# Sparse attention on dense [source, target] fields, two heads to a step

## The diff under test

The fields are built as [source, target] (the roles of the two indices are exchanged in the binning), and 16 steps take two heads each. The empty places are filled by a bf16 product of a scaled identity with a 0/1 mask, added in PSUM behind the scores. The weighing happens in the layout of the scores and gives the row sums beside it; the 128x2 sums are inverted, GpSimd multiplies each row, and only then TensorE transposes the probabilities, which ScalarE copies out of PSUM. The score products of two heads use 64 rows of TensorE each, and their value products 64 columns each. The two count fields are transposed once, for the relational layers. The output projection is made pair by pair. The load of w1 comes later, since its place in the ring now holds probabilities.

```diff
-STEPS = H * NC
-EXP_LAG, VALUE_LAG = 5, 7
-INVERT_LAG = VALUE_LAG + 2 * NC + 1
+PAIRS = H // 2
+STEPS = PAIRS * NC
...
 
-        exps, at = carve(pool_mem, 0, [2, NC, N])
-        probs, at = carve(pool_mem, at, [NC, N])
-        inv_sum, at = carve(pool_mem, at, [N])
-        none_t, none = probs, ring[:, 3, :].rearrange("p (c n) -> p c n", c=NC)
+        exps, at = carve(pool_mem, 0, [H, N])
+        odd_probs, at = carve(pool_mem, at, [2, NC, N])
+        even_probs = ring[:, 1:3, :].rearrange("p e (c n) -> p e c n", c=NC)
...
+        def exps_of(j, e):
+
+            return exps[:, (2 * j + e) % H, :]
+
+        def probs_of(h):
+
+            return (even_probs, odd_probs)[h // 2 % 2][:, h % 2]
+
...
-            sp.wait_ge(slot_mm, NS)
-            sp.dma_start(w1_sb, w1.rearrange("(c p) n -> p c n", p=P)).then_inc(w1_in, 16)
-
-            sp.wait_ge(prob_done, 2 * NC)
+            sp.wait_ge(inverted, NC)
             for c in range(NC):
                 sp.dma_start(w2_sb[:, c], w2[2 * P * c:2 * P * (c + 1), :].rearrange("(k p) n -> p k n", p=P)).then_inc(w2_in, 16)
             for layer, (w_to, root_to, w_done) in enumerate(((w_a, root_a, wa_in), (w_b, root_b, wb_in))):
-                sp.wait_ge(prob_done, (5, 8)[layer] * NC)
+                if layer == 1:
+                    sp.wait_ge(value_mm, PAIRS - 1)
+                    sp.dma_start(w1_sb, w1.rearrange("(c p) n -> p c n", p=P)).then_inc(w1_in, 16)
+                sp.wait_ge(inverted, (3, 4)[layer] * NC)
                 for c in range(NC):
                     for t in range(TYPES):
                         from_rows = w_rows[layer].rearrange("(c s) (q t i) n -> c t (s q) i n", s=2, q=4, t=TYPES)[c, t]
                         sp.dma_start(w_to[:, c, t, :], from_rows).then_inc(w_done, 16)
                 sp.dma_start(root_to, roots[layer].rearrange("(c p) n -> p c n", p=P)).then_inc(w_done, 16)
 
-            sp.wait_ge(head_done, H // 2)
+            sp.wait_ge(value_mm, PAIRS)
             sp.dma_start(gate_rows, gates.unsqueeze(0).to_broadcast([P, 2 * TYPES, C])).then_inc(gates_in, 16)
...
-            for pair in range(H // 2):
-                pool.wait_ge(head_sums, 4 * (pair + 1))
-                pool.tensor_scalar(inv_sum, inv_sum, TINY, None, ALU.max).then_inc(sums_kept, 1)
-                pool.wait_ge(inverted, pair + 1)
-                pool.tensor_tensor(heads_t[:, pair, :], heads_t[:, pair, :], inv_sum, ALU.mult).then_inc(head_done, 1)
+            for j in range(STEPS):
+                pool.wait_ge(inverted, j + 1)
+                for e in range(2):
+                    pool.tensor_scalar(exps_of(j, e), exps_of(j, e), inverse[:, j, e:e + 1], None, ALU.mult).then_inc(normed, 1)
...
+            def counts_turned(t, c):
+
+                act.wait_ge(counts_mm, NC * t + c + 1)
+                act.activation(counts_t[t][:, c, :], ps[:, 4 + c, :], ACT.Copy).then_inc(counts_ev, 1)
+
+            def exponentials(j):
+
+                act.wait_ge(max_ready, j + 1)
+                if j >= H // 2:
+
+                    act.wait_ge(prob_mm, 2 * (j - H // 2 + 1))
+                for e in range(2):
+                    act.activation(exps_of(j, e), ps[:, 2 * (j % 2) + e, :], ACT.Exp, scale=-1.0,
+                                   bias=neg_max[:, j, e:e + 1]).then_inc(exp_done, 1)
+
+            def probs_turned(j):
+
+                pair, r = divmod(j, NC)
+                if pair >= 2 and r == 0:
+
+                    act.wait_ge(value_mm, pair - 1)
+                for e in range(2):
+                    act.wait_ge(prob_mm, 2 * j + e + 1)
+                    act.activation(probs_of(2 * pair + e)[:, :, r * P:(r + 1) * P],
+                                   ps[:, 4 + e, :].rearrange("p (c n) -> p c n", c=NC), ACT.Copy).then_inc(prob_ev, 1)
+
+            def heads_out(pair):
+
+                act.wait_ge(value_mm, pair + 1)
+                act.activation(heads_t[:, pair, :], ps[:, 6 + pair % 2, :], ACT.Copy).then_inc(head_done, 1)
+
+            act.activation(gate[:, 0, 0:1], colv[:, 0:1], ACT.Exp, scale=0.0).then_inc(table_in, 1)
+            for c in range(NC):
+                counts_turned(0, c)
+            for i in range(STEPS + LAG + 1):
+                if i < STEPS:
+                    exponentials(i)
+                if i == 0:
+
+                    act.wait_ge(none_ready, NC)
+                if i < 2:
+                    counts_turned(1, 2 * i)
+                    counts_turned(1, 2 * i + 1)
+                j = i - LAG
+                if j >= NC and j % NC == 0:
+                    heads_out(j // NC - 1)
+                if 0 <= j < STEPS:
+                    probs_turned(j)
...
+            dve.wait_ge(ident_ready, 2)
+            dve.tensor_scalar(no_edge[:, :], ident[:, :], NO_EDGE, None, ALU.mult).then_inc(mask_ready, 1)
...
+            def no_edges(r):
+
+                dve.scalar_tensor_tensor(none[:, r, :], mats[:, r, H, :], -1.0, mats[:, r, H + 1, :],
+                                         ALU.mult, ALU.is_equal).then_inc(none_ready, 1)
+
+            def largest(j):
+
+                bank = 2 * (j % 2)
+                dve.wait_ge(score_mm, j + 1)
+                dve.tensor_reduce(neg_max[:, j, :], ps[:, bank:bank + 2, :], AX, ALU.min).then_inc(max_ready, 1)
+
+            def weigh(j, e):
+
+                pair, r = divmod(j, NC)
+                dve.wait_ge(exp_done, 2 * j + e + 1)
+                dve.tensor_tensor_reduce(out=exps_of(j, e), in0=exps_of(j, e), in1=mats[:, r, 2 * pair + e, :], scale=1.0, scalar=TINY,
+                                         op0=ALU.mult, op1=ALU.add, accum_out=sums[:, j, e:e + 1]).then_inc(weighed, 1)
+
+            def invert(j):
+
+                dve.wait_ge(weighed, 2 * (j + 1))
+                dve.reciprocal(inverse[:, j, :], sums[:, j, :]).then_inc(inverted, 1)
+
+            no_edges(0)
+            no_edges(1)
+            for i in range(STEPS + 2):
+                if i < STEPS:
+                    largest(i)
+                if i < 1:
+                    no_edges(2)
+                    no_edges(3)
+                if i >= 2:
+                    invert(i - 2)
+                if 1 <= i < STEPS + 1:
+                    weigh(i - 1, 0)
+                    weigh(i - 1, 1)
+            dve.wait_ge(late_in, 16)
...
+            def scores(j):
+
+                pair, r = divmod(j, NC)
+                if j >= 2:
+                    pe.wait_ge(exp_done, 2 * (j - 1))
+                for e in range(2):
+                    own = slice(D * e, D * e + D)
+                    mm(ps[:, 2 * (j % 2) + e, :], q_t[own, pair, r * P:(r + 1) * P], k_t[own, pair, :], start=True, stop=False)
+                pe.wait_ge(mask_ready, 1)
+                pe.wait_ge(none_ready, r + 1)
+                for e in range(2):
+                    last = mm(ps[:, 2 * (j % 2) + e, :], no_edge[:, :], none[:, r, :], start=False, stop=True)
+                last.then_inc(score_mm, 1)
+
+            def turn_counts(t):
+
+                for c in range(NC):
+                    if t == 1:
+                        pe.wait_ge(counts_ev, c + 1)
+                    for r in range(NC):
+                        last = nc.tensor.transpose(ps[:, 4 + c, r * P:(r + 1) * P], mats[:, r, H + t, c * P:(c + 1) * P], ident[:, :])
+                    last.then_inc(counts_mm, 1)
+
+            def turn_probs(j):
+
+                for e in range(2):
+                    pe.wait_ge(normed, 2 * j + e + 1)
+                    if j >= 1:
+                        pe.wait_ge(prob_ev, 2 * j + e - 1)
+                    for c in range(NC):
+                        last = nc.tensor.transpose(ps[:, 4 + e, c * P:(c + 1) * P], exps_of(j, e)[:, c * P:(c + 1) * P], ident[:, :])
+                    last.then_inc(prob_mm, 1)
+
+            def values(pair):
+
+
+                pe.wait_ge(prob_ev, 2 * NC * (pair + 1))
+                if pair >= 2:
+                    pe.wait_ge(head_done, pair - 1)
+                for c in range(NC):
+                    for e in range(2):
+                        h = 2 * pair + e
+                        last = mm(ps[D * e:D * e + D, 6 + pair % 2, :], v[:, c, h * D:(h + 1) * D], probs_of(h)[:, c, :],
+                                  start=c == 0, stop=c == NC - 1)
+                last.then_inc(value_mm, 1)
+
+            def heads_product(pair):
+
+
+                pe.wait_ge(head_done, pair + 1)
+                for n in range(NC):
+                    product(n, [(heads_t[:, pair, n * P:(n + 1) * P], wo_sb[:, pair, :])], x1_mm if pair == PAIRS - 1 else None,
+                            start=pair == 0, stop=pair == PAIRS - 1)
+
+            for i in range(STEPS + LAG + 1):
+                if i < STEPS:
+                    scores(i)
+                if i < TYPES:
+                    turn_counts(i)
+                if i == LAG:
+                    pe.wait_ge(counts_ev, TYPES * NC)
+                j = i - LAG
+                if i == STEPS:
+
```

(149 more changed lines are left out.)

72 lines of the change are left out of this document (29 added, 43 removed).

## What the kernel has to compute

```python
scores = jnp.einsum('ehd,ehd->eh', q[row], k[col]) * scale + bias
m = jax.ops.segment_max(scores, row, num_segments=L)
p = jnp.exp(scores - m[row])
ssum = jax.ops.segment_sum(p, row, num_segments=L)
alpha = p / ssum[row]
out = jax.ops.segment_sum(alpha[:, :, None] * v[col], row, num_segments=L)
att = out.reshape(L, C) @ Wo + bo
...
x = x + att
z = _ln(x, ln2_g, ln2_b)
ff = jax.nn.silu(z @ W1 + b1) @ W2 + b2
...
agg = jax.ops.segment_sum(msg, row, num_segments=x.shape[0])   # twice, in the relational layers
```

## Baseline

| | us |
|---|---|
| median of 3 runs | 643.53 (642.14 to 644.43) |
| the profiled execution | 641.44, span 639.7 |
| last slot added, masks begin on VectorE | 332.85 |
| first scores on TensorE | 338.15 |
| last product of the values begins | 409.44 |
| output projection on TensorE | 411.95 to 425.9 |
| its first sum is taken by VectorE | 423.38 |
| TensorE busy over the span | 554.8 (87%) |
| VectorE / ScalarE / GpSimd busy | 318.5 / 193.3 / 266.6 |

### Its profile

The page is one execution under the profiler, slowest core; times in us unless marked ns, Lnnn a source line. Parts: engine busy times, 40 slices in busy tenths (PEclk is TensorE's granted clock), DMA queues, the critical chain, the costliest instruction groups (busy, mean ns, idle before and its releaser), DMA issues.

```text
span 639.7 us, 6601 instructions
## 1 busy us (share of the span) xinstructions
PE 554.8 (87%) x1975; PEld 259.7 (41%) x1975; DVE 318.5 (50%) x763; ACT 193.3 (30%) x427; POOL 266.6 (42%) x221
## 2 busy tenths in 40 slices
PE   4677888895566799999979999879999999999996
PEld 1112222221110465555545555338844444444442
DVE  7992853005600399899896688765023300330033
ACT  0214211000000897877705444315211111001200
POOL 9577777777562899999910011200000000000000
PEclk9997999999787799999988999997999999999999
DMA  8994999999799700000020305270000000000001
GB/s 311 406 416 180 389 408 376 412 398 404 256 422 421 305 2 1 2 1 2 1 99 34 132 1 176 76 208 1 1 1 0 1 0 0 0 1 0 0 17 49
DMA packets 25586, 94.50 MB, mean 148 GB/s; under 512 B 4176, under 2 KB 6608, under 8 KB 18768
## 3 DMA queue, kind: packets, MB, share of 16 engines
q1 hardware_dynamic: 20880, 89.63, 36.4%
q0 software_dynamic: 4384, 4.43, 2.0%
q10 hardware_dynamic: 288, 0.03, 0.0%
HBM read 84.41 MB, written 9.67 MB: 147 GB/s over the span
## 4 chain that ended last, share of the span: by engine, by line
PE 70%; DMA 15%; DVE 9%; issue 3%; ACT 2%; another core or an unknown queue 0%; SPq 0%; DVEq 0%; POOL 0%; ACTq 0%
PE ps L895 32%; PE ps L1006 16%; DMA ring<-whole 13%; PE ps L917 6%; PE ps L1072 5%; PE ps L1019 4%; PE ps L1040 3%; PE ps L1028 2%; DVE dense L781 2%; PE ps L890 2%; DVE dense L750 1%; DVE dense L633 1%; DMA ring<-left 1%; ACT dense L481 1%; DVE pool_mem L810 1%
## 5 line engine op out<-in xcount | busy, mean ns | idle before, releaser
L436 POOL DMA_INDIRECT edge_rows<-pool_mem x128 | 124.0, 969 | 50.2 <-issue 44.4
L781 DVE TENSOR_TENSOR dense<-ps,dense 128x160 f32 x384 | 103.0, 319 | 56.6 <-PE ps L1006 55.4
L917 PE MATMUL ps<-ring,wrows 128*32 128x512 f32 x576 | 93.7, 708 | 30.6 <-DMA ring<-whole 26.4
L1006 PE MATMUL ps<-ring,pool_mem 128*128 128x320 f32 x384 | 113.6, 450 | 6.3 <-ACT pool_mem L546 3.8
L280 POOL TENSOR_TENSOR ring<-pool_mem 128x1280 f32<-128x1280 f32 x48 | 110.8, 2338 | 15.7 <-PE ps L917 14.1
L1006 PEld LDWEIGHTS ps<-ring,pool_mem 128*128 128x128 f32 x384 | 67.4, 192 | 52.9 <-DVE dense L781 28.8
L895 PE MATMUL ps<-dense,qk 128*128 128x512 f32 x192 | 83.1, 592 | 0.0
L537 ACT ACTIVATE ring<-iota_f,pool_mem 128x128 f32<-128x128 f32 x192 | 61.2, 390 | 1.6
L917 PEld LDWEIGHTS ps<-ring,wrows 128*32 128x32 f32 x576 | 18.7, 119 | 95.2 <-issue 36.3
L895 PE MATMUL ps<-pool_mem,dense 128*128 128x512 f32 x128 | 55.8, 594 | 1.6 <-ACT pool_mem L607 1.6
L895 PEld LDWEIGHTS ps<-dense,qk 128*128 128x128 f32 x192 | 36.2, 190 | 44.0 <-issue 44.0
(11 more groups left out here) (138 smaller groups left out, 536.6 us busy)
## 6 DMA issues: line engine op xcount, KB each, us to landing
ring<-whole SPq DMA_DIRECT2D x48, 1024.0 KB
ring<-left SPq DMA_DIRECT2D x16, 768.0 KB
w_rows<-wrows SPq DMA_DIRECT2D x16, 256.0 KB
dense<-w_rows SPq DMA_DIRECT2D x16, 256.0 KB
edge_rows<-dense POOLq DMA_DIRECT2D x2, 1296.0 KB, 10.5
pool_mem<-edge_rows SPq DMA_DIRECT2D x1, 2160.0 KB, 11.7
edge_rows<-pool_mem POOLq DMA_INDIRECT x128
ring<-w SPq DMA_DIRECT2D x1, 2048.0 KB, 7.5
```

The costliest lines, as they stand in the source:

```text
L436: pool.indirect_dma_start(out=edge_rows, out_offset=bass.IndirectOffsetOnAxis(ap=edge_idx[:, j:j + 1], axis=0), in_=fields[:, j, :], in_of ...
L781: dve.tensor_tensor(to, got[:, own], to, ALU.add).then_inc(added, 1)
L917: last = mm(ps[32 * q:32 * q + 32, 4 + bank, :], att_blk[:, layer, v].rearrange("p t i -> p (t i)"), ring[:, k, block * C:(block + 1) * C] ...
L1006: mm(ps[:, s % SLOT_BANKS, 0:SLOT_W], targets[:, turn, :], rhs[:, turn, :], start=True, stop=True).then_inc(slot_mm, 1)
```

## Timing with the edit

About level: a run takes 0.43% more time than it did.

The changed kernel takes 645.25 us (median of 20 runs, 641.24 to 648.73) against 643.02 us before (20 runs); the ratio is 1.0043, 95% interval 1.0023 to 1.0062. It is a little slower. The ratios leave out the few executions counted as slow and are not the quotients of the medians. The profiled execution has a span of 644.7 us (mean granted clock 0.938). It and the profiled execution of before lie 5.0 us apart where the medians lie 2.2 apart, so the table may show the difference somewhat too large.

What follows compares the result with a forecast made beforehand. TensorE was taken as the limit, other engines close: 2.5 us of masks and first scores, 16 steps of 3.6 (58) and an 18 us tail make 78 us of attention instead of 90.5, so 631 us, range 620 to 644.

Steps and rivals of the forecast that it cites:

- TensorE's share, up to 3.5 us for two heads: TensorE in an attention step: scores 0.86, transposes 0.88, values 0.86, masks at most 0.86; up to 3.5 us instead of 4.3.
- The assumption about rows of TensorE: Attention scores: products of two heads on 64 rows each were assumed to cost as much as one head's, 0.86 us.
- VectorE 3.1 us and ScalarE 2.8 us: Attention step: VectorE's minimum, two weighings and accumulators about 3.1 us; ScalarE's four passes at up to 0.69, 2.8 us.
- GpSimd 3.0 us, from one row of 1.49 us: Attention step: GpSimd's two multiplications, priced by its only 128x512 row with a scalar, 1.49 us, make 3.0 us.
- A step of 3.6 us: Attention, two heads a step: four engines at some 3 us plus waits between them; 16 steps make 58 us.
- The tail of 18 us after the last exponentials: End of attention: projections of three pairs at 3.4 each, last transposes, values 3.4, a copy, one product; about 18 us.
- The moved load and the other stages keep their pace: Outside attention: the load of w1 lands ahead of the feed-forward layer; stages before and after keep their pace.
- The way to a slower kernel: Attention: a step costs 4.6 to 4.9 us, the whole 96, the kernel about 649 us; chance of slower 0.10.
- its two conditions: Attention steps: two heads' score products don't overlap, and GpSimd's multiplication takes half as long again beside a busy VectorE.

## Review

### Why the prediction was wrong

The forecast was a kernel faster by 12 us; it came out 2.2 us slower (645.25 against 643.02 us, ratio 1.0043).

**The main cause is a loop of waits through GpSimd's multiplications, closed by the place of the inverse in VectorE's order.** The row sums of a step (of two heads and 128 sources) were inverted one step late, behind the next minimum in VectorE's order. GpSimd's two multiplications follow the inverse, TensorE's transposes wait for them, the next scores stand behind these transposes in TensorE's queue, and the next minimum and inverse wait for those scores. That inverse is the one of two steps later, so a turn of some 10 us makes only two steps: the trace shows 20.4 us for four. (In every second turn the longest way goes from the minimum through the exponentials, the copies and the values of a pair to the next scores, 9.9 us against 10.5 through GpSimd.) So steps came every 4.69 us, where the engines' own work is about 3 to 3.8 us. With the inverse alone moved right behind its own weighing a turn makes three steps; the kernel took 633.88 us (ratio 0.9847) and a step 3.61 us. With the transposes moved one step further back instead a turn makes three steps too, and a step took 3.95 us, though GpSimd's multiplications were nearly as slow as before (1.87 us in the mean, against 1.905).

Point by point:

- *TensorE's share, up to 3.5 us for two heads:* right. Scores of two heads on 64 rows each took 1.13 us together, as one head's took 1.02 before; the masks took 0.60, eight transposes about 1.1, and the values of a pair 3.65 for four steps. The assumption about rows of TensorE, which no row of before showed, held. The Trainium skill (TensorE: Matmul & The Clock Gate, "The mechanism" in Part 3) says that tiles with different row groups overlap; the trace agrees, with the 1.13 us.
- *VectorE 3.1 us and ScalarE 2.8 us:* right. The minimum of two banks took 1.22, a weighing 0.70 and 0.08, the inverse 0.15, 2.9 together; two exponentials and two copies took 2.6.
- *GpSimd 3.0 us, from one row of 1.49 us:* mis-sized. That row was taken while VectorE mostly waited for GpSimd (5.2 us of waits around four such rows, 6.0 us). In the new place it runs beside the weighings, and the mean was 1.905, so 3.8 us for a step. With transposes four steps behind the scores GpSimd multiplied for 41 us without a break at 1.88 us each, at a step of 3.95 us: GpSimd at that rate is the limit right behind the loop. That kernel took 641.96 us, but GpSimd's rate is not the main reason why it gained so little: of the 11.1 us that its steps saved, a later first minimum and a longer end took back 7.0.
- *A step of 3.6 us "with waits that pass from one to the other":* this is the step that failed. The forecast set the step 0.1 us above TensorE's 3.5 and some 0.6 above the other engines, and did not follow one wait through the queues until it came back to its start. Fifteen steps took 70.3 us instead of 54, which is 16 of the 18 us by which the attention (96.0 us, forecast 78) was missed; the tail adds 3.5, and some 2 us came back at the start and behind the last minimum. The 3.6 was reachable: 3.61 with the inverse moved, 3.81 with VectorE multiplying in GpSimd's place (634.29 us).
- *The tail of 18 us after the last exponentials:* 21.5 measured (408.3 to 429.85 us), the smaller miss. The sum began with the projections of three pairs, but values of the third pair and transposes of two steps stood ahead of them until 412.1.
- *The moved load and the other stages keep their pace:* right, 214.9 us from the projection's first sum to the end against 216.3 (one execution of each).
- *The way to a slower kernel:* right in its numbers by luck. It put a step at 4.6 to 4.9 us and the attention at 96, and 4.69 and 96.0 were measured. But one of its two conditions did not hold, since the scores did overlap; GpSimd slowed down by 28%, not by half; and the loop was not in it.

One cause was a follower. TensorE's mean granted clock between 340 and 400 us was 0.84 instead of 1.00, since it now waited. Unread products in the gaps brought it to 0.99, and the kernel took 643.28 us (ratio 0.9996 against 1.0043), a step still 4.33 us. The clock cost some 3 us, which is at the edge of what these runs can tell, and the loop the larger part: at the same clock (0.99 to 1.00) a step took 4.33 us with the loop, 3.95 with the transposes further back and 3.61 with the early inverse.

What stays open: moving the inverse both shortened the loop and let GpSimd's first multiplication run beside the minimum instead of beside the weighings; a multiplication fell from 1.905 to 1.756 us. That accounts for at most 32 x 0.15 = 4.8 of the 14.3 us by which the attention became shorter, but the two were not run apart, and the clock, which came back to 1.00 there, is in those 14.3 us as well.

### What to carry to other kernels

When a change brings several engines to nearly the same work per step, don't add a margin to the longest of them: follow one result through every in-order queue until it meets itself, and divide that time by the number of steps it spans. A cheap instruction that others wait for belongs right behind what it needs; here a 0.15 us inverse, placed one step late, cost some 12 us (ratio 1.0043 against 0.9847). And price an engine's work by a row that ran beside the neighbours it will have, not by one that ran alone.

### What the runs showed of the hardware

GpSimd's 128x512 multiplication by a scalar of each row took 1.56 us with VectorE idle, and 2.46 us with two of VectorE's weighings beside it; next to VectorE's minimum, which reads PSUM, it took 1.56 again in the kernel with the early inverse. The Trainium skill (SBUF — State Buffer, "Who interferes with whom") says that a VectorE instruction with two SBUF inputs contends with a GpSimd instruction that reads SBUF, while `tensor_reduce` doesn't; these rows agree.

Which of the two becomes longer differs with their order. The multiplication that took 2.46 us began at 343.60, when the first of two weighings had already begun (343.42), and both weighings kept their usual 0.67 and 0.69 us. In the kernel with the early inverse a multiplication began 0.18 us ahead of a weighing; it kept its 1.56 us, and the weighing took 1.04:

```profile
345.15 1.56 POOL L464 TENSOR_SCALAR pool_mem<-pool_mem,inverse 128x512 f32<-128x512 f32 x1
345.33 1.04 DVE L828 CUSTOM_DVE_ANT_0 pool_mem<-pool_mem,dense 128x512 f32<-128x512 f32 x1
```

In the changed kernel one began 0.60 us ahead of a weighing, and neither became longer:

```profile
365.62 1.56 POOL L464 TENSOR_SCALAR pool_mem<-pool_mem,inverse 128x512 f32<-128x512 f32 x1
366.22 0.67 DVE L828 CUSTOM_DVE_ANT_0 pool_mem<-pool_mem,dense 128x512 f32<-128x512 f32 x1
```

So neither engine kept the other out for the whole of an instruction there; what decides it these rows leave open.

TensorE's granted clock fell after a wait. In the changed kernel TensorE waited 2.4 us for GpSimd in front of the transposes at 346.21, and 1.2 us more in front of the next four at 348.52. The clock, the last figure but two in these rows of stretches (start:end, length, busy us of each engine), was 1.00 before and about 0.5 from there, the lower of its two levels (1.2 and 2.4 GHz):

```profile
340.00:346.00 6.00, 3.77 (x18) 1.16 (x16) 5.10 (x14) 3.96 (x8) 2.40 (x1) 1.00 0.00 0
346.00:348.50 2.50, 1.09 (x4) 0.72 (x4) 1.13 (x4) 1.75 (x3) 2.50 (x3) 0.52 0.00 0
348.50:352.40 3.90, 3.88 (x10) 1.59 (x11) 0.00 (x0) 0.60 (x1) 3.04 (x2) 0.50 0.00 0
```

Four transposes took 1.09 us there, as against 0.66 at a clock of 1.00, and the scores at 349.57 took 2.08 us instead of 1.13. In the kernel with products in those gaps all scores between 344 and 402 us took 1.13.
